# The last mixture-of-experts layer computed on sorted rows in 39 blocks instead of densely

## The diff under test

The last `moe1` is replaced by `sparse_moe`. It normalises all tokens, routes them in two halves, and computes for each of a token's two choices a row number in a DRAM table `by_expert`, in which every expert owns 2048 rows. 32 indirect DMAs, one for each of 16 token tiles and each of the two choices, scatter the normalised rows (128 features, the gate and an index) into this table. The shared expert runs densely on all four chunks meanwhile. Then 39 blocks of 128 rows (4096 rows fill 32, and seven more cover the experts' partly filled ones) are each loaded, transposed, sent through their expert's weights, which are chosen by a register, scaled by the gate and stored at the same row numbers in a second table, `y_by_expert`. After the last store, 32 indirect DMAs fetch the two results of every token, VectorE adds both to x, and each chunk is stored. The first dense stage also writes zeros into both tables, 17,280 rows each, in 18 DMAs behind the weight loads. `gelu_ffn` no longer prepares the first chunk of the last stage. `constants` builds small tables on GpSimd at the start.

```diff
...
 VC = HD + 1
...
+NBP = NB + 1
...
+ROW = D + 2
+GATE, WHO = D, D + 1
+HALVES = 2
+TPH = TILES // HALVES
+CPH = CHUNKS // HALVES
...
+BLANK_ROWS = ROOM // P // 9
...
+            constants(m, pool, step)
...
+        blank = m.sb("blank" + tag, [P, BLANK_ROWS * ROW], stack=stack) if loads else None
...
+                sp.wait_ge(blanked, 1)
+                for r in range(0, ROOM // P, BLANK_ROWS):
+                    sp.dma_start(lanes[:, r * ROW:(r + BLANK_ROWS) * ROW], blank[:, :]).then_inc(loaded, 16)
+                lanes = m.y_by_expert.rearrange("(p r) d -> p (r d)", p=P)
+                for r in range(0, ROOM // P, BLANK_ROWS):
+                    sp.dma_start(lanes[:, r * D:(r + BLANK_ROWS) * D], blank[:, 0:BLANK_ROWS * D]).then_inc(loaded, 16)
+                sp.wait_ge(loaded, 16 * (len(loads) + 2 * (ROOM // P // BLANK_ROWS)))
...
+            if loads:
+                nc.gpsimd.memset(blank[:, :], 0.0).then_inc(blanked, 1)
...
+def sparse_moe(m, kind, out=None):
...
+        @block.sync
+        def _(sp):
+            for h in range(HALVES):
+                t = slice(h * TPH, (h + 1) * TPH)
+                sp.wait_ge(normed, (h + 1) * TPH)
+                sp.dma_start(rows[:, t, 1, 0:D], rows[:, t, 0, 0:D]).then_inc(copied[h], 16)
+            sp.wait_ge(tables_ready, 1)
+            sp.wait_ge(scattered, 16 * TILES * TOPK)
+            first = {}
+            def store_y(b):
+                sp.wait_ge(b_scaled, b + 1)
+                sp.dma_start(m.y_by_expert[bass.ds(first[b], P), :], yb[:, b % YR, :]).then_inc(y_sent[b % YR], 16)
+            for b in range(NB):
+                if b % 4 == 0:
+                    _, at = nc.values_load_multi_w_load_instructions(row_i[0:1, b:b + 4], engines=[SP], min_val=0,
+                                                                     max_val=ROOM - P)
+                    first.update(zip(range(b, b + 4), at))
+                if b >= XR:
+                    store_y(b - XR)
+                sp.dma_start(xb[:, b % XR, :], m.by_expert[bass.ds(first[b], P), :]).then_inc(x_loaded[b % XR], 16)
+            for b in range(NB - XR, NB):
+                store_y(b)
+            if out is not None:
+                for c in range(CHUNKS):
+                    sp.wait_ge(x_final, c + 1)
+                    sp.dma_start(out[0, c * CHUNK:(c + 1) * CHUNK, :].rearrange("(t p) d -> p t d", p=P),
+                                 m.X[:, c * TPC:(c + 1) * TPC, :]).then_inc(stored, 16)
+                sp.wait_ge(stored, 16 * CHUNKS)
...
+                    .then_inc(rstd_ready, 1)
+            pool.wait_ge(who_ready, 1)
+            for h in range(HALVES):
+                pool.wait_ge(copied[h], 16)
+                pool.wait_ge(slots_ready, h + 1)
+                for k in range(TOPK):
+                    for j in range(TPH):
+                        nc.gpsimd.indirect_dma_start(m.by_expert[:, :], bass.IndirectOffsetOnAxis(slots[:, h, k, j:j + 1], 0),
+                                                     rows[:, h * TPH + j, k, :], None).then_inc(scattered, 16)
+            for i in range(YR):
+                pool.wait_ge(y_sent[i], 16 * len(range(i, NB, YR)))
+            for t in range(TILES):
+                for k in range(TOPK):
+                    nc.gpsimd.indirect_dma_start(y2[:, t, k * D:(k + 1) * D], None, m.y_by_expert[:, :],
+                                                 bass.IndirectOffsetOnAxis(slots[:, t // TPH, k, t % TPH:t % TPH + 1], 0))\
+                        .then_inc(y_loaded[t // TPC], 16)
...
+            shared(0)
+            positions(1)
+            shared(1)
+            shared(2)
+            shared(3)
+            experts = {}
+            def turn_x(b):
+                pe.wait_ge(x_loaded[b % XR], 16 * (b // XR + 1))
+                if b >= 2:
+                    pe.wait_ge(b_xT, b - 1)
+                nc.tensor.transpose(m.ps[:, XB[b % 2], 0:P], xb[:, b % XR, 0:D], m.ident[:, :]).then_inc(b_turned, 1)
...
+            def up(b):
+                pe.wait_ge(b_xT, b + 1)
+                if b >= 2:
+                    pe.wait_ge(b_hid, b - 1)
+                e = experts[b]
+                nc.tensor.matmul(m.ps[:, UB[b % 2], 0:HID1 * P], xbT[:, b % 2, :],
+                                 m.ew1[:, bass.ds(e, 1), :].rearrange("p o h -> p (o h)"), start=True, stop=True)
+                nc.tensor.matmul(m.ps[:, UB[b % 2], HID1 * P:2 * HID1 * P], xbT[:, b % 2, :],
+                                 m.ew3[:, bass.ds(e, 1), :].rearrange("p o h -> p (o h)"), start=True, stop=True).then_inc(b_up, 1)
+            def turn_h(b):
+                pe.wait_ge(b_hid, b + 1)
+                if b >= 2:
+                    pe.wait_ge(b_hT, b - 1)
+                for i in range(HID1):
+                    last = nc.tensor.transpose(m.ps[:, HB[b % 2], i * P:(i + 1) * P], hid[:, b % 2, i * P:(i + 1) * P], m.ident[:, :])
+                last.then_inc(b_hturned, 1)
+            def down(b):
+                pe.wait_ge(b_hT, b + 1)
+                if b >= 2:
+                    pe.wait_ge(b_scaled, b - 1)
+                else:
+                    pe.wait_ge(x_updated, CHUNKS)
+                e = experts[b]
+                for i in range(HID1):
+                    last = nc.tensor.matmul(m.ps[:, YB[b % 2], 0:D], hidT[:, b % 2, i * P:(i + 1) * P],
+                                            m.ew2[:, bass.ds(e, 1), i, :].rearrange("p o d -> p (o d)"), start=(i == 0),
+                                            stop=(i == HID1 - 1))
+                last.then_inc(b_y, 1)
+            pe.wait_ge(tables_ready, 1)
+            for n in range(NB + 3):
+                if n % 4 == 0 and n < NB:
+                    _, es = nc.values_load_multi_w_load_instructions(expert_i[0:1, n:n + 4], engines=[PE], min_val=0,
+                                                                     max_val=E - 1)
+                    experts.update(zip(range(n, n + 4), es))
+                if n < NB:
+                    turn_x(n)
+                if 1 <= n <= NB:
+                    up(n - 1)
+                if 2 <= n <= NB + 1:
+                    turn_h(n - 2)
+                if n >= 3:
+                    down(n - 3)
...
+            normalise(1)
+            exps(0)
+            store_xT(2)
+            store_xT(3)
+            exps(1)
+            for c in range(CHUNKS):
+                shared(c)
+            def store_bxT(b):
+                act.wait_ge(b_turned, b + 1)
+                if b >= 2:
+                    act.wait_ge(b_up, b - 1)
+                nc.scalar.activation(xbT[:, b % 2, :], m.ps[:, XB[b % 2], 0:P], ACT.Copy).then_inc(b_xT, 1)
+            def silu_of(b):
+                act.wait_ge(b_up, b + 1)
+                if b >= 2:
+                    act.wait_ge(b_hid, b - 1)
+                nc.scalar.activation(silu[:, b % 2, :], m.ps[:, UB[b % 2], 0:HID1 * P], ACT.Silu).then_inc(b_silu, 1)
+            def store_hT(b):
+                act.wait_ge(b_hturned, b + 1)
+                if b >= 2:
+                    act.wait_ge(b_y, b - 1)
+                nc.scalar.activation(hidT[:, b % 2, :], m.ps[:, HB[b % 2], 0:HID1 * P], ACT.Copy).then_inc(b_hT, 1)
+            for n in range(NB + 2):
+                if n < NB:
+                    store_bxT(n)
+                if 1 <= n <= NB:
+                    silu_of(n - 1)
+                if n >= 2:
+                    store_hT(n - 2)
...
+            def places(h):
+                dve.wait_ge(pos_ready, h + 1)
+                at = m.ps[:, POS, h * TPH * E:(h + 1) * TPH * E].rearrange("p (t e) -> p t e", e=E)
...
+                step(nc.vector.reduce_sum(slot_f[:, :, :], placed[:, :, :, :], AX.X))
+                nc.vector.tensor_copy(slots[:, h, :, :], slot_f[:, :, :]).then_inc(slots_ready, 1)
+                dve.wait_ge(slots_ready, h + 1)
...
+                                               op0=ALU.mult, op1=ALU.add).then_inc(x_updated, 1)
+            norm(0)
+            norm(1)
+            shifts(0)
+            shifts(1)
+            scores(0)
+            choose(0)
+            gates(0)
+            tally(0)
+            places(0)
+            scores(1)
+            shared(0)
+            choose(1)
+            tally(1)
+            gates(1)
+            places(1)
+            shared(1)
+            dve.wait_ge(normed, TILES)
+            update(0)
+            tables()
+            update(1)
+            for c in range(2, CHUNKS):
+                shared(c)
+                update(c)
+            dve.wait_ge(tables_ready, 1)
+            def gate_hid(b):
+                dve.wait_ge(b_silu, b + 1)
+                if b >= 2:
+                    dve.wait_ge(b_hturned, b - 1)
+                nc.vector.tensor_tensor(hid[:, b % 2, :], m.ps[:, UB[b % 2], HID1 * P:2 * HID1 * P], silu[:, b % 2, :], ALU.mult)\
+                    .then_inc(b_hid, 1)
+            def scale_y(b):
+                dve.wait_ge(b_y, b + 1)
+                if b >= YR:
```

(80 more changed lines are left out.)

231 lines of the change are left out of this document (added).

## What the kernel has to compute

```python
def _L1_ffn_ref(x, w_router, w1, w3, w2, sw1, sw3, sw2):      # xf: 2048 x 128
    probs = softmax(xf @ w_router)                            # 8 experts
    top_vals, top_idx = top_k(probs, 2)
    gates = top_vals / sum(top_vals)
    cw = einsum('tk,tke->te', gates, one_hot(top_idx, 8))
    h1 = einsum('td,edh->eth', xf, w1)                        # h = 256
    h3 = einsum('td,edh->eth', xf, w3)
    y = einsum('eth,ehd->etd', silu(h1) * h3, w2)
    out = einsum('etd,te->td', y, cw)
    return out + silu(xf @ sw1) * (xf @ sw3) @ sw2

x = x + 0.5 * _L0_ffn_ref(layernorm(x), ...)
x = x + _L0_attn_ref(layernorm(x), ...)                       # softmax attention
x = x + 0.5 * _L0_ffn_ref(layernorm(x), ...)
x = x + 0.5 * _L1_ffn_ref(layernorm(x), ...)
x = x + _L1_attn_ref(x, ...)                                  # decay attention, then a GELU layer
x = x + 0.5 * _L1_ffn_ref(layernorm(x), ...)                  # <- the layer that is changed
```

## Baseline

| | before |
|---|---|
| median time | 1758.57 us (1756.35 to 1761.33) |
| the profiled execution | 1761.28 us, span 1759.5 us |
| PE busy | 1546.8 us, 88% |
| DVE busy | 1362.0 us, 77% |
| ACT busy | 831.9 us, 47% |
| POOL busy | 243.7 us, 14% |
| DMA | 24.89 MB, HBM written 4.19 MB |

### Profiler output for the unedited kernel

The page is one execution under the profiler, slowest core; times in us unless marked ns, Lnnn a source line. Parts: engine busy times, 40 slices in busy tenths (PEclk is TensorE's granted clock), DMA queues, the critical chain, the costliest instruction groups (busy, mean ns, idle before and its releaser), DMA issues. The chain is left out here.

```text
span 1759.5 us, 24300 instructions
## 1 busy us (share of the span) xinstructions
PE 1546.8 (88%) x8309; PEld 680.4 (39%) x8309; DVE 1362.0 (77%) x2383; ACT 831.9 (47%) x1494; POOL 243.7 (14%) x228
## 2 busy tenths in 40 slices
PE   6998499999999999999998888999954455789999
PEld 3443212333333333333234333666631122466666
DVE  5775799999999999999616776566658999556554
ACT  2443407888888888888874433222222000232221
POOL 2222320000000000000001222111011334201110
PEclk8999658999999999999999998999976677799999
DMA  6000211000100100000000000000000000000000
GB/s 169 13 0 1 94 33 24 12 13 27 25 10 12 39 9 10 19 19 3 2 1 1 0 0 1 1 0 0 1 0 1 0 0 0 1 1 7 6 6 7
DMA packets 31358, 24.89 MB, mean 14 GB/s; under 512 B 9036, under 2 KB 28280, under 8 KB 31256
## 3 DMA queue, kind: packets, MB, share of 16 engines
q1 hardware_dynamic: 31256, 23.59, 4.9%
HBM read 17.41 MB, written 4.19 MB: 12 GB/s over the span
## 5 line engine op out<-in xcount | busy, mean ns | idle before, releaser
L1377 DVE TENSOR_REDUCE mx<-ps 128x1 f32<-128x512 f32 x1024 | 633.5, 682 | 15.8 <-PE ps L1265 12.2
L1348 ACT ACTIVATE xT<-ps 128x512 f32<-128x512 f32 x512 | 264.4, 602 | 104.4 <-PE ps L1302 104.4
L1348 ACT ACTIVATE xn<-ps 128x512 f32<-128x512 f32 x512 | 264.9, 607 | 50.2 <-PE ps L1302 50.2
L1265 PE MATMUL ps<-ka,qa 40*128 40x512 bf16 x1024 | 262.5, 416 | 1.2 <-DVE mx L1377 1.2
L851 ACT ACTIVATE silu<-ps 128x512 f32<-128x512 f32 x144 | 85.3, 596 | 265.2 <-PE ps L824 261.8
L1265 PEld LDWEIGHTS ps<-ka,qa 40*128 40x128 bf16 x1024 | 88.2, 110 | 314.6 <-DVE mx L1377 285.1
L1302 PE MATMUL ps<-qa,ka 40*128 40x512 bf16 x1024 | 203.5, 381 | 4.8 <-DMA qb<-neg_turned 4.8
L1302 PE MATMUL ps<-qb,kb 44*128 44x512 bf16 x1024 | 202.2, 380 | 0.0
L886 DVE TENSOR_TENSOR hid<-ps,silu 128x512 f32<-128x512 f32 x144 | 97.8, 690 | 91.4 <-PE ps L828 89.5
L824 PE MATMUL ps<-xT,ew 128*128 (+1 forms) x288 | 151.0, 606 | 6.4 <-PEq L1724 4.8
L814 PEld LDWEIGHTS ps<-ew,hid 128*128 128x128 f32 x1152 | 138.7, 192 | 30.6 <-issue 29.9
(11 more groups left out here) (241 smaller groups left out, 1837.5 us busy)
## 6 DMA issues: line engine op xcount, KB each, us to landing
qa<-q_parts SPq DMA_DIRECT2D x160, 16.0 KB
ew<-in_L_ffn_w_dram SPq DMA_DIRECT2D x2, 1024.0 KB
qb<-q_parts SPq DMA_DIRECT2D x128, 16.0 KB
kb<-k_parts SPq DMA_DIRECT2D x64, 32.0 KB
qb<-neg_turned SPq DMA_DIRECT2D x128, 6.0 KB
ka<-k_parts SPq DMA_DIRECT2D x30, 64.0 KB
wraw<-in_L_ffn_w_dram SPq DMA_DIRECT2D x3, 512.0 KB, 6.7
q_parts<-part SPq DMA_DIRECT2D x4, 384.0 KB, 2.6
```

What stands on the lines that cost most here:

```text
L1265: nc.tensor.matmul(m.ps[:, S1B[n % len(S1B)], :], queries, ka[r, g % 2, hp, kc * CHUNK:(kc + 1) * CHUNK], start=True, stop=True)\
L1348: nc.scalar.activation(ex[kt % P_RING][:, h, :], m.ps[:, S2B[s % len(S2B)], :], ACT.Exp).then_inc(exped, 1)
L1377: nc.vector.reduce_max(mx[:, u % 2, h, qt, kc:kc + 1], m.ps[:, S1B[n % len(S1B)], :], AX.X).then_inc(s1_used, 1)
```

## A guess before measuring

The prediction took TensorE to bound the kernel where the change acts; the sparse stage's serial terms summed to 208 us from about 1558 us, an end near 1766 us. It predicted 1767 us, between 1722 and 1815.

## Timing with the edit

Change in run time: -0.42%.

The changed kernel takes 1751.05 us (1747.52 to 1755.95) beside 1758.49 us before, medians of eight executions each: 0.9958 of it, with a 95% interval of 0.9943 to 0.9974. It is faster by 7.4 us, where slower was the likelier forecast.

What follows compares the result with a forecast made beforehand.

Steps and rivals of the forecast that it cites:

- norms and routing, to the first scatter: Start of the sparse stage: two norms, transposes, logits and some 25 chained small VectorE operations, serial, estimated at 22 us.
- 32 scatters: Indirect DMAs after routing, before the blocks: estimated at 1.2 us each, 38 us.
- last landing, first load: Between the scatter and the blocks: the last scatter's landing and the first block's load, 5 us.
- 39 blocks, with filling: Expert blocks of the sparse stage: 2.3 us each, 90 us, plus 6 us to fill the pipeline.
- the last store's landing: After the blocks, before the gathers: the last store lands, 2 us.
- 32 fetches: Indirect DMAs gathering the results after the last store's landing: 38 us.
- sums and output: End of the sparse stage, after the gathers: sums and output, 7 us.
- the two DMA phases: Scatter and gathers in the sparse stage: TensorE idle in both, eating the gain from its more than halved work.
- the price of a block: Per block in the sparse stage: about 1.7 us of TensorE, taken as 2.3 us with hand-overs and register loads.
- the removed preparation: GELU stage: no longer preparing the first chunk ahead removes about 3 us of that stage.
- The way that the forecast named to a faster kernel: Sparse stage: indirect DMA at 0.8 us and block at 1.9 us cut the sum by 41 us, to 1725 us.
- The zeros: First dense stage: 17.8 MB of zeros written where DMA is idle, costing nothing.

## Afterwards

### Why the forecast of a slower kernel was wrong

The forecast was 1767 us, from a sum of 1766 us, with slower as the likelier side (0.54 against 0.36 for faster). The kernel took 1751.05 us, 0.9958 of before. The time lies in the stated range of 1722 to 1815 us, the direction was wrong. The profiled execution of the changed kernel has a span of 1750.5 us, and the steps of the sum stand against it so:

| step | forecast | trace |
|---|---|---|
| the GELU stage's end | 1558 us | 1554.1 us |
| norms and routing, to the first scatter | 22 | 22.4 |
| 32 scatters | 38 | 40.5 |
| last landing, first load | 5 | 5.2 |
| 39 blocks, with filling | 96 | 80.3 |
| the last store's landing | 2 | 2.0 |
| 32 fetches | 38 | 40.4 |
| sums and output | 7 | 5.6 |
| end | 1766 us | 1750.5 us |

**The main cause of the measured gain.** About 5 of the 7.4 us come from work that `gelu_ffn` no longer does, not from running fewer matmuls. Before, VectorE ran the routing of the last stage's first chunk between the GELU stage's chunks, and the stage's last sums stood behind it in the same queue; TensorE's transposes and logits did the same to its products. The stage took 34.0 us from its table load to its last sum, and takes 28.9 us. Two runs show it apart from the sparse stage: the dense kernel of before with only this removal (its first chunk then runs on what the stages before left in its input and gates) took 1752.56 us beside 1757.42 us, 0.9968 (0.9957 to 0.9978), and the changed kernel with only this work put back took 1758.73 us, 0.9999 of before (0.9986 to 1.0012). The work is not saved in the changed kernel but moved: the sparse stage normalises and routes all tokens itself, in its first 22.4 us.

The traces show a second cost of the same preparation. In the kernel before, TensorE stood still for 4.8 us in front of the dense stage, the granted clock was then 0.55 for its first 3.4 us, and the stage took 199.0 us. With only the removal the wait was 2.1 us, the clock 1.00, and the same dense stage took 197.3 us. So the removal is worth 6.6 us between those two executions and 4.9 us by the medians, whose interval goes from 3.9 to 7.6 us: the greater part of the gain at least, and it may be all of it.

**What sparsity was worth.** Nearly nothing: the dense last stage had 199.0 us, or 197.3 us where nothing was prepared ahead of it, and the sparse one has 196.4 us. TensorE's busy time fell from 1546.8 to 1460.5 us, and the blocks together take 80.3 us where the eight dense experts took 167 us (5.22 us for one expert and chunk, 32 times). But 22 us of routing and 81 us of scatter and fetches came to stand one behind the other around them. That the gain is eaten by the two DMA phases was forecast, and the runs bear it out: half of the fetches left out gave 19.9 us, about the price of 16 issues at 1.27 us, and half of the scatters left out gave 16.9 us, of which 14.2 us lie ahead of the first block; there the shared expert's matmuls became the next limit. Of the 2.6 us between 199.0 and 196.4 us, 1.7 us go with the preparation; whether the remaining 0.9 us are real stays open, as the timings do not separate even 2.5 us from zero.

**The step that failed: the price of a block.** The forecast took 1.7 us of TensorE's work for a block, which was right (1.64 us measured; it had read an instruction of 128 columns as 0.117 us, where its rows give 0.112 us, 16 in 1.79 us). It added 0.6 us a block for hand-overs and register loads, 2.3 us in all, and 6 us for filling: 96 us. The blocks take 80.3 us, at 1.95 us from one to the next (38 steps in 74.0 us). The price of a block makes 14 us of these 15.7 us (39 times 0.35 us) and the filling 2 us; 15.7 us is also the distance between 1766 and 1750.5 us, as the other misses cancel, and it turned the sign. The part that was oversized is the hand-overs: TensorE, ScalarE and VectorE work on different blocks at a time, and with the expert held constant and nine row buffers instead of six the blocks came every 1.64 us without a gap, at 1740.43 us. Nearly all that is above 1.64 us is the register loads: with nine buffers alone four blocks took 7.56 us instead of 6.56 us, 0.25 us a block. The wait that the profile of the changed kernel names, for the block's rows from DRAM, costs next to nothing by itself: nine buffers removed it, the blocks took 79.0 us instead of 80.3 us in the traces, and the kernel 1749.88 us instead of 1751.05 us, which is within the difference between executions, because TensorE's own stall lies at the same place.

**A smaller miss: the GELU stage.** The forecast took 3 us for the removed preparation, and it was 5.1 us. It does not say what the 3 us are made of. The traces split the 5.1 us: counted from the stage's table load, its last products are done 2.5 us sooner (28.1 us instead of 30.6 us), and the addition that needs them, which waited another 2.7 us behind 5.1 us of routing on VectorE, now follows at once. Another 1.3 us lie ahead of this stage, less than the difference of a few us between executions.

**An indirect DMA.** No row of the kernel before had one, and the 1.2 us that the forecast took for each stood on none; measured is 1.27 us on average for scatters and fetches alike, so that the two phases took 80.9 us and not 76 us. The way that the forecast named to a faster kernel (0.8 us for an indirect DMA and 1.9 us for a block, 1725 us) came true in its second half alone, at 1.95 us from block to block. The Trainium skill, "Perfetto Trace Analysis", section "DMA Instruction — SWDGE (GPSIMD)", says that the end shown for such an instruction is the end of descriptor generation, not of the movement. By that, the 0.96 us are GpSimd building the descriptors, and this case's trace agrees with it as far as it shows: the data of a scatter landed 2.3 us after the issue (median), and the next issue came after 1.27 us and did not wait for it. "DMA: Bandwidth & Descriptors" in the Trainium skill, section "Anatomy of one DMA — SWDGE (gpsimd) path", calls descriptor generation small within a fixed cost of about 2.0 us; here, with 32 of them in a row, the issues at 1.27 us each, 0.96 us of it the instruction, are what adds up and not the landings, and the measurement decides.

**The zeros.** The 18 DMAs that blank both tables were held to be free. They are issued from 45.4 to 66.5 us, and the next stage's first score matmul starts at 215.7 us instead of 214.9 us: 0.8 us, within the difference of single executions. No run took them out, so that they cost nothing is not shown.

### What to carry to other kernels

When one stage is replaced, look first at the stage before it: work prepared there for the old stage may have been dearer than it seemed, since it sits in the queues ahead of that stage's own last instructions, and its removal can be timed by itself. Before a dense loop is exchanged for gathered rows, count the indirect DMAs at their issue pace on GpSimd (here 1.27 us for 128 rows) and add them in full wherever nothing else runs beside them; the matmul time saved has to be more than that sum and the routing together. And in a software pipeline like this one, where the engines work on different blocks and none but the fullest is short of time, price a block by the work of its fullest engine plus that engine's own sequencer work, with little or no allowance for hand-overs; a wait that the profile names there may lie on top of another one of the same length, and only a run that removes it shows which.

### What the runs showed of the hardware that was not expected

```profile
L1211 PEldq FUSED_REGOPS  x40: 146/148/169, 1606.9 to 1692.2; - x40
...
L1211 PEldq TENSOR_LOAD <-expert_i x10: 331/336/523, 1606.3 to 1690.8; - x10
```

Together about 1.0 us for four blocks, and with nine row buffers four blocks took 1.0 us more than without these loads (7.56 and 6.56 us), so all of it reaches the time: 0.6 us as a gap in front of the next transpose, and the rest as wider steps between the matmuls of the blocks on either side. The issue pace of indirect DMAs is very even, 0.94 to 0.97 us of work with 0.30 us between for nearly all 64, whether they read or write DRAM. And the granted clock was lower behind some of TensorE's gaps. In the routing phase, where TensorE is fed in short pieces, it was 0.54 of full speed, mostly the lower level of 1.2 GHz, against 0.96 in the blocks. After the idle wait of 14 us in front of the first block it was 0.50 from 1622.2 to 1627.4 us, and the first four blocks took 7.9 us; with half of the scatters left out TensorE had no such wait, the clock was 1.00, and the same four took 5.8 us.
